# Order of the first two passes and of the draining passes in a two-layer graph kernel on one core

## The chip, the cores and the metric

The kernel runs on one core of a Trainium2 chip (trn2). The metric is the device time of one execution in microseconds (us), as the median of its runs. The engines are TensorE (PE), VectorE (DVE), ScalarE (ACT), GpSimd (POOL) and SyncE (SP), which here only issues DMAs.

## The reference, cut to what matters

128 graphs of 64 nodes with 384 features. Each gets one masked multi-head attention (12 heads of 32) and then two layers of a directed graph network, each stage on the normalised and clipped input, with residuals around both.

```
h = relu(layernorm(x));  x = x + attention(h, adj)        # softmax(q k / sqrt(32) + beta adj, masked) v
h = relu(layernorm(x))
for r in 0, 1:                                           # the two graph layers
    a = softmax(h h' / sqrt(384)) * adj;  a = a / sum(a)
    c = (a above) (h Wl' + bl) + diag(a) (h Ws' + bs) + (a below) (h Wr' + br)
    h = relu(layernorm(c) * g + b)
out = x + h
```

## The kernel before, in words

Four graphs (256 node rows, two tiles of 128 partitions) are one unit u; U = 32 units. The kernel is a software pipeline written out by hand. In pass i every engine serves unit i in the attention, unit i-1 in the first graph layer (letter E), unit i-2 in the second (letter F), and unit i-3 in the output. Passes run from -2 to 34: `iterations` writes -2 to 3 and 30 to 34 out and puts 4 to 29 into a loop. Passes 0 and 1 fill the pipeline. Pass 32 has no attention any more, only E of unit 31 and F of unit 30; pass 33 has only F of unit 31.

All products are done with numbers split into two half-precision parts ("hi" and "lo"), three products for each: ScalarE writes the high half, GpSimd or VectorE the low one. Weights are split once, at the start: ScalarE writes `w_hi` (line 607), VectorE `w_lo` (line 963). Weights 0 to 2 are the attention's, 3 to 5 the first layer's, 6 to 8 the second layer's. They land in buffers that are needed only later.

Each engine works its own list in order, with waits on counting semaphores. TensorE's list in a full pass is:

- queries and keys (line 419, three banks), values (429), the three transposes of F's input (`TF`, line 411), which need E's normalised output of the pass before (ScalarE line 614)
- the first two side products of E (`DE`, line 457), which need the turned input `hT_E`
- attention scores (510), which need the queries moved by DMA into `qx_both`
- similarity of both layers (444), E's self product, all of F's side and self products (`DF`), E's next side product
- the flip of the graph attention (476), the attention's probabilities times values (532), the rest of `DE`, and the contexts `CF` and `CE` (491)

The eight PSUM banks are assigned in `BANKS`. `wait_bank` looks through the list `FILLS` backwards for the last fill of a bank and waits for its reader. The two `DE` self and side fills k = 2 and 3 share bank 0.

VectorE adds biases while it takes `DE` and `DF` out of PSUM (line 1034) into a ring of two buffers `d_full`, forms the contexts' sums (1043), norm statistics (974, 978), score sums and maxima (1053, 1059), the attention's sums and reciprocals (992 to 998) and the output (1090, 1094). ScalarE exponentiates the scores (694, 696), scales the attention (675), writes high halves (636, 639, 649) and clips the output (726). GpSimd subtracts the maxima (872), writes the probabilities' low half (880), low halves of `DE` and `DF` (849), multiplies by the adjacency (834, 840), takes the roots for the norms (814 to 825), writes the first layer's low half `z_nat` (866) and that of the attention's input (858), adds the residual's bias (896) and issues the output's DMA (903). In pass 0 it also scales the bias rows (922).

SP's queue in a full pass: load the residual (321), turn the first layer's input by a DMA transpose (328, `z_nat` to `hT_E`), move the queries (340, four DMAs), load and turn the attention's input (345, 352), copy the values (364), load the adjacency (378), turn the probabilities (389, two DMAs), load the next mask (298), store the residual (397). In pass 0 the bias rows (369, 371) and weights 6 to 8 (302) stand between the values and the probabilities.

GpSimd ends a pass so:

```
                if live(u0):
                    inverse_root("1", u0)
                    first_layer_lo(u0, 0)
                if live(uE):
                    inverse_root("E", uE)
                if live(u0):
                    first_layer_lo(u0, 1)
```

## Time and profile before

| | |
|---|---|
| median of 3 runs | 1268.79 us (1267.3 to 1269.85) |
| the profiled execution, its own time | 1265.7 us |
| its span, first to last instruction | 1264.1 us |
| mean granted TensorE clock | 0.973 of full speed |
| busy share: TensorE, VectorE, ScalarE, GpSimd | 92%, 75%, 58%, 80% |

The rows in the section after next are from one execution. A timeline row gives the start and the length in us, the engine and line, the operation with output and input and a count; brackets at its end give the idle time before it and what ended that. A row of waits gives who waited for whom: the total, how often, and the longest.

### The profile page before, as it was taken

The page shows a single profiled execution, that of the slowest core. Times are in us where ns is not written, and L with a number is a line of the kernel's source. Part 1 is how long each engine was busy: PE and PEld are TensorE (multiplying, and loading weights), DVE is VectorE, ACT ScalarE, POOL GpSimd, SP SyncE. Part 2 cuts the span into 40 slices and gives each one's busy share as a digit, 9 for nine tenths or more (in the row PEclk, how much of TensorE's full clock was granted, in tenths as well). Part 3 has the DMA queues.
Part 4 walks back from the last instruction along what each step waited for, and adds up shares of the span by engine and source line. Part 5 has one row for each costly group of instructions (what it writes and reads, how often), then busy time and mean ns, then how long its engine had stood idle before and what let it go on. Part 6 is the DMA issues. An engine that isn't in the chain of part 4 may idle for free.

```text
span 1264.1 us, 45450 instructions
## 1 busy us (share of the span) xinstructions
PE 1163.3 (92%) x16832; PEld 829.2 (66%) x16832; DVE 949.5 (75%) x2052; ACT 736.4 (58%) x1662; POOL 1011.1 (80%) x1271
## 2 busy tenths in 40 slices
PE   3259999999999999999999999999999999999774
PEld 2247776767777777677777776777777767777442
DVE  3645877778888787788887878888878778877643
ACT  3445565666565666566656565666565656664531
POOL 3556888898888888988888889888888898887743
PEclk9689999999999999999999999999999999999887
DMA  7665655566655555666564556665655566655211
GB/s 201 161 134 117 127 108 120 121 145 133 144 121 126 111 123 120 145 133 143 121 129 111 121 120 145 133 142 121 131 110 120 121 143 134 142 111 113 61 16 25
DMA packets 385404, 154.93 MB, mean 123 GB/s; under 512 B 340304, under 2 KB 377040, under 8 KB 385360
## 3 DMA queue, kind: packets, MB, share of 16 engines
q1 hardware_dynamic: 376656, 141.74, 50.4%
q0 software_dynamic: 8704, 12.58, 6.0%
q8 instruction: 29, 0.48, 0.2%
q14 instruction: 15, 0.12, 0.0%
HBM read 40.25 MB, written 25.17 MB: 52 GB/s over the span
## 4 chain that ended last, share of the span: by engine, by line
PE 87%; DVE 3%; POOL 3%; issue 2%; DMA 2%; ACT 1%; SPq 0%; POOLq 0%; DVEq 0%; ACTq 0%
PE bank L457 31%; PE bank L429 22%; PE bank L419 13%; PE bank L510 5%; PE bank L491 5%; PE bank L532 4%; PE bank L444 3%; PE bank L476 1%; PE bank L411 1%; DMA qx_both<-q_both 1%; DMA hT_E<-z_nat 1%; DVE c_F L1043 1%; DMA hT_A<-h_nat 0%; DVE c_E L1043 0%; POOL p_nat L880 0%
## 5 line engine op out<-in xcount | busy, mean ns | idle before, releaser
L1034 DVE TENSOR_TENSOR d_full<-bank,bias_rows 128x384 f32<-128x384 f32 x256 | 142.2, 555 | 117.6 <-PE bank L457 117.2
L457 PE MATMUL bank<-w_hi,hT_E 128*64 128x384 f16 x1536 | 208.7, 332 | 16.5 <-issue 11.4
L457 PE MATMUL bank<-w_hi,hT_F 128*64 128x384 f16 x1536 | 200.8, 330 | 0.0
L419 PE MATMUL bank<-hT_A,w_hi 128*128 128x256 f16 x1152 | 193.4, 275 | 0.0
L419 PE MATMUL bank<-hT_A,w_lo 128*128 128x256 f16 x576 | 158.9, 276 | 20.0 <-DMA hT_A<-h_nat 18.1
L849 POOL TENSOR_TENSOR d_half_E<-d_full,d_half_E 128x384 f16<-128x384 f32 x128 | 127.7, 1104 | 14.8 <-ACT d_half_E L649 14.5
L457 PEld LDWEIGHTS bank<-w_hi,hT_E 128*64 128x64 f16 x1536 | 98.9, 111 | 58.9 <-issue 33.9
L457 PE MATMUL bank<-w_lo,hT_E 128*64 128x384 f16 x768 | 133.7, 331 | 0.0
L457 PE MATMUL bank<-w_lo,hT_F 128*64 128x384 f16 x768 | 127.7, 328 | 0.3 <-issue 0.3
L849 POOL TENSOR_TENSOR d_half_F<-d_full,d_half_F 128x384 f16<-128x384 f32 x128 | 114.8, 916 | 12.2 <-ACT d_half_F L649 12.2
L457 PEld LDWEIGHTS bank<-w_hi,hT_F 128*64 128x64 f16 x1536 | 87.7, 110 | 54.8 <-issue 20.0
L419 PEld LDWEIGHTS bank<-hT_A,w_hi 128*128 128x128 f16 x1152 | 113.8, 99 | 13.8
L694 ACT ACTIVATE p_nat<-s 128x768 f16<-128x768 f32 x64 | 53.5, 837 | 115.4 <-POOL s L872 115.4
L880 POOL TENSOR_TENSOR p_nat<-s,p_nat 128x768 f16<-128x768 f32 x64 | 104.7, 1654 | 13.8 <-ACT s L696 13.4
L872 POOL TENSOR_TENSOR s<-s,s_max 128x768 f32<-128x768 f32 x64 | 104.7, 1827 | 4.9 <-DVE s_max L1059 4.9
L429 PE MATMUL bank<-w_hi,hT_E 128*128 128x384 f16 x384 | 104.9, 328 | 0.6 <-issue 0.6
L429 PE MATMUL bank<-w_hi,hT_F 128*128 128x384 f16 x384 | 104.7, 328 | 0.0
L649 ACT CAST d_half_E<-d_full 128x384 f16<-128x384 f32 x128 | 63.7, 529 | 67.2 <-DVE d_full L1034 67.2
L429 PE MATMUL bank<-w_hi,hT_A 128*128 128x384 f16 x384 | 98.8, 326 | 0.0
L866 POOL TENSOR_TENSOR z_nat<-z,z_nat 128x384 f16<-128x384 f32 x64 | 58.6, 915 | 50.3 <-ACT z L639 50.3
L896 POOL TENSOR_TENSOR x_res<-x_res,param_rows 128x768 f32<-128x768 f32 x32 | 58.2, 1818 | 49.3 <-DVE y L1094 48.2
L675 ACT ACTIVATE attn<-ea,rden 128x128 f32<-128x128 f32 x128 | 41.0, 390 | 92.0 <-POOL ea L840 72.3
(133 smaller groups left out, 3231.2 us busy)
## 6 DMA issues: line engine op xcount, KB each, us to landing
v_dup<-v_both SPq DMA_DIRECT2D x128, 198.0 KB, 5.5
x_ln<-x SPq DMA_DIRECT2D x32, 384.0 KB, 3.9
x_res<-x SPq DMA_DIRECT2D x32, 384.0 KB, 3.1
qx_both<-q_both SPq DMA_DIRECT2D x128, 96.0 KB, 2.3
out<-x_res SPq DMA_DIRECT2D x32, 384.0 KB, 2.5
out<-y POOLq DMA_DIRECT2D x32, 384.0 KB, 7.0
adj<-adj SPq DMA_DIRECT2D x64, 64.0 KB, 2.4
adjs<-adj SPq DMA_DIRECT2D x31, 128.0 KB, 4.1
```

Source lines behind the costliest of these rows:

```text
L419: last = nc.tensor.matmul(out_ap, wh[:, w, c, m * P:(m + 1) * P], h_[:, c, hh, node0:node0 + nodes], start=(n == 0), stop=(n == 3 * C - 1))
L429: last = nc.tensor.matmul(out_ap, h_[:, c, hh, t * P:(t + 1) * P], wh[:, w, c, :], start=(n == 0), stop=(n == 3 * C - 1))
L457: last = nc.tensor.matmul(out[side * N:(side + 1) * N, 0:D], h_[:, c, hh, at], wh[:, wround(r, which), c, :], start=(n == 0), stop=(n == 3 ...
L491: last = nc.tensor.matmul(ps(g, t)[own, 0:D], aT[:, ah, slot + t, own], d_half[stage_][:, t, gr, dh, :], start=(n == 0), stop=(n == 2))
L510: last = nc.tensor.matmul(dst, qx[qh][:, c * UG + graph, slot:slot + 2, :].rearrange("p h q -> p (h q)"), k_half[kh][:, c, graph * N:(grap ...
L649: nc.scalar.copy(d_half[stage_][:, t, gr, 0, :], d_full[:, of, gr, :])\
L849: nc.gpsimd.tensor_tensor(d_half[stage_][:, t, gr, 1, :], d_full[:, of, gr, :], d_half[stage_][:, t, gr, 0, :], ALU.subtract)\
L866: nc.gpsimd.tensor_tensor(z_nat[:, :, 1, t, :], z1[:, t, :].rearrange("p (c d) -> p c d", c=C), z_nat[:, :, 0, t, :], ALU.subtract).then_i ...
L872: nc.gpsimd.tensor_tensor(rows_of, rows_of, s_max[:, t, :].unsqueeze(2).to_broadcast([P, PAIRS * G, N]), ALU.subtract).then_inc(sem["s_sub ...
L880: nc.gpsimd.tensor_tensor(p_nat[:, t, :, 1:3, :], s[:, t, :, :].rearrange("p a (g k) -> p a g k", g=G), p_nat[:, t, :, 0:4:3, :], ALU.subt ...
L896: nc.gpsimd.tensor_tensor(x_res[:, :, :], x_res[:, :, :], param_rows[:, 0:1, :].to_broadcast([P, T, D]), ALU.add)\
L1034: nc.vector.tensor_tensor(dst, ps(g, 3 * t + which)[:, 0:D], bias_rows[:, r, which // 2, :], ALU.add)\
```

## The change

SP: in pass 0 the bias and weight loads go behind the probabilities' transposes. In pass 1 the queries are moved first, then the first layer is turned, then the residual loaded. TensorE: in pass 1 the scores come before the first layer's products. ScalarE: in pass 1 all queries and keys before the first layer's input, the exponentials before `DE`'s high halves, and the split of weights 6 to 8 there instead of in pass 0; VectorE's part of that split moves with it, to the place ahead of the attention sums. GpSimd: the bias rows are scaled at the start of pass 1; in every pass the second low half of the first layer comes before E's root. In pass 32 (`seam`) every engine does E whole and then F. In pass 33 the output of unit 30 is clipped and issued after the similarity's part. The landing buffers of the weights change, and `d_full`'s waits follow the new order.

```diff
--- before.py
+++ after.py
@@ -70,6 +70,11 @@
+
+FILLS_SEAM = (
+    [("TF", 0), ("TF", 1), ("DE", 0), ("DE", 1), ("U", 0), ("DE", 2), ("DE", 3), ("DE", 4), ("A", 0), ("DE", 5)]
+    + [("CE", 0), ("CE", 1)] + [("DF", k) for k in range(6)] + [("CF", 0), ("CF", 1)]
+)
...
@@ -197,10 +202,10 @@
-        late = chunks_of(*(b[:, :, :].rearrange("p t d -> p (t d)") for b in (c_s["E"], c_s["F"], x1_old, y, z1)))
+        late = chunks_of(*(b[:, :, :].rearrange("p t d -> p (t d)") for b in (c_s["E"], c_s["F"], y, z1, w_space)))
         last = chunks_of(d_half["F"][:, :, :, :, :].rearrange("p t g x d -> p (t g x d)").bitcast(F32),
                          hT["F"][:, :, :, :].rearrange("p c x n -> p (c x n)").bitcast(F32),
-                         d_half["E"][:, :, :, :, :].rearrange("p t g x d -> p (t g x d)").bitcast(F32))
+                         w_space[:, 2:5, :].rearrange("p t d -> p (t d)"))
...
@@ -275,13 +286,13 @@
-        def iterations(eng, body):
+        def iterations(eng, body, seam=None):
             for i in SPECIAL_FIRST:
                 body(i)
             with eng.Fori(*LOOP) as i:
                 body(i)
             for i in SPECIAL_LAST:
-                body(i)
+                (seam if seam is not None and is_last(i - 1) else body)(i)
@@ -312,34 +323,48 @@
...
+                sp.wait_ge(sem["x1_saved"], due("x1_saved", i - 1))
...
+                sp.dma_start(x_res[:, :, :], x_rows(i)).then_inc(sem["xres_in"], 16)
+
+            def turn_first_layer(uE):
+                sp.wait_ge(sem["z_lo"], due("z_lo", uE))
+                sp.nop(nofuse=True)
+                sp.dma_start_transpose(hT["E"][:, :, :, :].rearrange("p c x (t n) -> p (c x t) n", t=T),
+                                       z_nat[:, :, :, :, :].rearrange("p c x t d -> p (c x t d)"))\
+                  .then_inc(sem["hE_turned"], 16)
+            def move_queries(i):
+                sp.wait_ge(sem["q_lo"], due("q_lo", i, 3))
+                sp.wait_ge(sem["q_hi"], due("q_hi", i, 3))
...
+                    sp.dma_start(qx_both[rows_j, :, j, :],
+                                 q_both[rows_j, :, :, :].rearrange("p x c (g q) -> p (x c g) q", q=N))\
+                      .then_inc(sem["qx_moved"], 16)
...
             def body(i):
                 uE, uO, v = i - 1, i - 3, i - 1
...
+                if is_first(uE):
+                    move_queries(i)
+                    turn_first_layer(uE)
+                    load_residual(i)
+                else:
+                    if live(i) and live(i - 1):
+                        load_residual(i)
+                    if live(uE):
+                        turn_first_layer(uE)
+                    if live(i):
+                        move_queries(i)
@@ -363,14 +388,6 @@
-                if is_first(i):
...
-                    for n in range(6, 9):
-                        load_weight(n)
@@ -389,6 +406,14 @@
                         sp.dma_start_transpose(pT[:, t, :, :, :].rearrange("p a g k -> p (a g) k"),
                                                p_nat[:, t, :, :, :].rearrange("p a x k -> p (a x k)"))\
                           .then_inc(sem["p_turned"], 16)
+                if is_first(i):
...
+                    for n in range(6, 9):
+                        load_weight(n)
@@ -553,13 +578,14 @@
                 if live(uF):
                     pe.wait_ge(sem["zE"], due("zE", uF))
                     transposes(i, "TF", "F", c_s["E"], uF)
-                if live(uE):
-                    if is_first(uE):
-                        pe.wait_ge(w_lo_done, 6 * C)
+                if is_first(uE):
+                    scores(i, u0)
+                    pe.wait_ge(w_lo_done, 6 * C)
+                if live(uE):
                     pe.wait_ge(sem["hE_turned"], due("hE_turned", uE))
                     pe.nop(nofuse=True)
                     weigh_sides(i, "DE", "E", 0, 0, range(G))
-                if live(u0):
+                if live(u0) and not is_first(uE):
                     scores(i, u0)
                 if joint_live(v):
                     wait_bank(pe, i, "U", 0)
@@ -594,7 +620,31 @@
...
-            iterations(pe, body)
+            def seam(i):
+                uE, uF, v = i - 1, i - 2, i - 1
+                pe.wait_ge(sem["zE"], due("zE", uF))
+                transposes(i, "TF", "F", c_s["E"], uF)
+                pe.wait_ge(sem["hE_turned"], due("hE_turned", uE))
+                pe.nop(nofuse=True)
+                weigh_sides(i, "DE", "E", 0, 0, range(G))
+                wait_bank(pe, i, "U", 0)
+                pe.nop(nofuse=True)
+                similarity("E", T)
+                pe.wait_ge(sem["tF_lo"], due("tF_lo", uF))
+                pe.wait_ge(sem["tF_hi"], due("tF_hi", uF))
+                pe.nop(nofuse=True)
+                similarity("F", 0).then_inc(filled["U"], 1)
+                weigh_self(i, "DE", "E", 0, 0)
+                weigh_sides(i, "DE", "E", 0, 1, range(G))
+                flip_attention(i, v)
+                weigh_self(i, "DE", "E", 0, 1)
+                context(i, "CE", "E", uE, v, T)
+                for t in range(T):
+                    weigh_sides(i, "DF", "F", 1, t, range(G))
+                    weigh_self(i, "DF", "F", 1, t)
+                context(i, "CF", "F", uF, v, 0)
+
+            iterations(pe, body, seam)
@@ -709,49 +759,65 @@
...
+            def clip(u):
+                act.wait_ge(sem["yb"], due("yb", u))
...
+            def second_layer_hi(u):
+                if is_first(u):
+                    act.wait_ge(w_lo_done, 9 * C)
+                if live(u + 1):
...
             def body(i):
                 u0, uE, uF, uO, v = i, i - 1, i - 2, i - 3, i - 1
-                if live(uE):
-                    relu_split(uE)
-                if live(u0):
+                if is_first(uE):
                     query_key_hi(u0, 0)
                     query_key_hi(u0, 1)
+                    query_key_hi(u0, 2)
+                if live(uE):
+                    relu_split(uE)
+                if live(u0) and not is_first(uE):
+                    query_key_hi(u0, 0)
+                    query_key_hi(u0, 1)
                 if live(uF):
                     norm_apply("E", uF, c_s["E"], c_s["E"], "zE")
-                if live(u0):
+                if live(u0) and not is_first(uE):
                     query_key_hi(u0, 2)
+                if live(u0):
                     value_hi(u0, 0)
-                if live(uO):
-                    act.wait_ge(sem["yb"], due("yb", uO))
-                    nc.scalar.activation(y[:, :, :], y[:, :, :], ACT.Relu).then_inc(sem["clipped"], 1)
+                if live(uO) and not is_last(uF):
+                    clip(uO)
...
+                    second_layer_hi(uF)
...
-                if is_first(uE):
-                    act.wait_ge(w_lo_done, 9 * C)
-                if live(uE):
+                if live(uE) and not is_first(uE):
                     weigh_hi("E", uE, 0)
                 if live(u0):
                     exp_scores(u0, 0)
                     exp_scores(u0, 1)
+                if is_first(uE):
+                    weigh_hi("E", uE, 0)
                 if joint_live(v):
                     similarity_exp(v)
+                if is_last(uF):
+                    clip(uO)
+                if is_first(uE):
+                    split_weights(range(6, 9))
                 if live(uF):
...
@@ -771,10 +837,23 @@
-                if is_first(u0):
-                    split_weights(range(6, 9))
+            def seam(i):
+                uE, uF, uO, v = i - 1, i - 2, i - 3, i - 1
+                relu_split(uE)
+                norm_apply("E", uF, c_s["E"], c_s["E"], "zE")
+                second_layer_hi(uF)
+                clip(uO)
+                weigh_hi("E", uE, 0)
+                similarity_exp(v)
+                weigh_hi("E", uE, 1, (0,))
+                attention_scale(v)
+                weigh_hi("E", uE, 1, (1,))
+                attention_hi(v)
+                weigh_hi("F", uF, 0)
+                weigh_hi("F", uF, 1)
+
+            iterations(act, body, seam)
@@ -866,6 +945,19 @@
+            def second_layer_lo(u):
...
+            def add_output(u):
+
+                pool.wait_ge(sem["x1_saved"], due("x1_saved", u))
+                pool.wait_ge(sem["clipped"], due("clipped", u))
+                pool.dma_start(out_rows(u), y[:, :, :], accum_op=ALU.add).then_inc(sem["stored"], 16)
@@ -888,6 +980,10 @@
+                if is_first(uE):
+                    pool.wait_ge(bias_in, 96)
+                    nc.gpsimd.tensor_scalar(bias_rows[:, :, :, :], bias_rows[:, :, :, :], WS, None, ALU.mult)\
+                        .then_inc(bias_scaled, 1)
...
+                if live(uO) and not is_last(uF):
+                    add_output(uO)
+                if live(uF):
+                    second_layer_lo(uF)
+                if live(uE) and not is_first(uE):
                     weigh_lo("E", uE, 0)
                 if live(u0):
                     subtract_max(u0, 0)
                     subtract_max(u0, 1)
-                if live(u0):
                     probabilities_lo(u0, 0)
                     probabilities_lo(u0, 1)
+                if is_first(uE):
+                    weigh_lo("E", uE, 0)
                 if joint_live(v):
                     weigh_adjacency(v)
-                if is_first(u0):
-                    pool.wait_ge(bias_in, 96)
-                    nc.gpsimd.tensor_scalar(bias_rows[:, :, :, :], bias_rows[:, :, :, :], WS, None, ALU.mult)\
-                        .then_inc(bias_scaled, 1)
+                if is_last(uF):
+                    add_output(uO)
                 if live(uF):
                     weigh_lo("F", uF, 0)
@@ -940,17 +1028,28 @@
                     first_layer_lo(u0, 0)
+                    first_layer_lo(u0, 1)
                 if live(uE):
                     inverse_root("E", uE)
-                if live(u0):
-                    first_layer_lo(u0, 1)
...
+            def seam(i):
+                uE, uF, uO, v = i - 1, i - 2, i - 3, i - 1
+                second_layer_lo(uF)
+                add_output(uO)
+                weigh_lo("E", uE, 0)
+                weigh_adjacency(v)
+                weigh_lo("E", uE, 1)
+                inverse_root("E", uE)
+                weigh_lo("F", uF, 0)
+                weigh_lo("F", uF, 1)
+                inverse_root("F", uF)
+
+            iterations(pool, body, seam)
@@ -1024,11 +1123,16 @@
-                        if stage_ == "F" and t == 0:
-                            dve.wait_ge(sem["d_loE"], due("d_loE", u, 3 + which))
+                        if stage_ == "F" and t == 0 and not is_last(u):
+                            before = u + 1 if is_last(u + 1) else u
+                            dve.wait_ge(sem["d_loE"], due("d_loE", before, 3 + which))
                         if stage_ == "F" and t == 1 and live(u + 1):
                             dve.wait_ge(sem["d_loE"], due("d_loE", u + 1, 1 + which))
-                        if stage_ == "E" and t == 1 and live(u - 1):
+                        if stage_ == "F" and is_last(u):
+                            dve.wait_ge(sem["d_loF"], due("d_loF", u - 1, 2 * t + 1 + which))
+                        if stage_ == "E" and t == 1 and is_last(u):
+                            dve.wait_ge(sem["d_loE"], due("d_loE", u - 1, 3 + which))
+                        elif stage_ == "E" and t == 1 and live(u - 1):
                             dve.wait_ge(sem["d_loF"], due("d_loF", u - 1, 1 + which))
@@ -1105,14 +1209,15 @@
-                if is_first(uE):
-                    dve.wait_ge(bias_scaled, 1)
-                if live(uE):
+                if live(uE) and not is_first(uE):
                     weigh_full("DE", "E", 0, uE, 0, range(2))
                 if live(u0):
                     dve.wait_ge(sem["madd"], due("madd", u0))
                     score_sums(u0, 0)
                     score_sums(u0, 1)
+                if is_first(uE):
+                    dve.wait_ge(bias_scaled, 1)
+                    weigh_full("DE", "E", 0, uE, 0, range(2))
@@ -1125,11 +1230,11 @@
-                if is_first(u0):
-                    split_weights(range(6, 9))
                 if live(uF):
                     weigh_full("DF", "F", 1, uF, 0, range(3))
                     weigh_full("DF", "F", 1, uF, 1, (0,))
+                if is_first(uE):
+                    split_weights(range(6, 9))
                 if joint_live(v):
@@ -1168,7 +1273,26 @@
+            def seam(i):
+                uE, uF, uO, v = i - 1, i - 2, i - 3, i - 1
+                output(uO)
+                weigh_full("DE", "E", 0, uE, 0, range(2))
+                similarity_max(v)
+                weigh_full("DE", "E", 0, uE, 0, (2,))
+                attention_sums(v)
+                weigh_full("DE", "E", 0, uE, 1, (0,))
+                attention_diagonal(v)
+                weigh_full("DE", "E", 0, uE, 1, (1,))
+                attention_lo(v)
+                weigh_full("DE", "E", 0, uE, 1, (2,))
+                add_same("CE", "E", uE, v, T)
+                norm_stats("E", uE, c_s["E"], "c_readyE")
+                for t in range(T):
+                    weigh_full("DF", "F", 1, uF, t, range(3))
+                add_same("CF", "F", uF, v, 0)
+                norm_stats("F", uF, c_s["F"], "c_readyF")
+
+            iterations(dve, body, seam)
```

## Rows read from the trace of the kernel before

**Rows 1.** The page, busy time, share of the span and instructions of each engine.

```profile
PE 1163.3 (92%) x16832; PEld 829.2 (66%) x16832; DVE 949.5 (75%) x2052; ACT 736.4 (58%) x1662; POOL 1011.1 (80%) x1271
```

**Rows 2.** TensorE's waits, 0 to 130 us: us in total, times, longest.

```profile
PE bank L532 <- DMA pT<-p_nat: 22.2, 2, 21.3
...
PE bank L457 <- issue: 6.2, 1, 6.2
PE bank L476 <- ACT attn L675: 5.1, 1, 5.1
PE bank L419 <- DVE hT_full L1153: 1.9, 1, 1.9
```

**Rows 3.** TensorE's waits, 130 to 1150 us.

```profile
PE bank L457 <- issue: 5.5, 24, 0.3
PE bank L457 <- DVE k_lo L1068: 1.0, 1, 1.0
...
PE bank L457 <- DMA hT_E<-z_nat: 0.6, 1, 0.6
```

**Rows 4.** TensorE's waits, 1155 to 1265 us.

```profile
PE bank L411 <- ACT c_E L614: 12.1, 2, 6.1
PE bank L444 <- POOL hT_F L908: 5.0, 1, 5.0
...
PE bank L510 <- DMA qx_both<-q_both: 1.1, 1, 1.1
```

**Rows 5.** Timeline of SP's queue, pass 0: start, us, what.

```profile
47.49 5.05 SPq L389 DMA_TRANSPOSE pT<-p_nat  x2
```

**Rows 6.** Timeline of GpSimd, passes 0 and 1.

```profile
38.73 3.81 POOL L880 TENSOR_TENSOR p_nat<-s,p_nat 128x768 f16<-128x768 f32 x2
47.16 4.11 POOL L922 TENSOR_SCALAR bias_rows<-bias_rows 128x1536 f32<-128x1536 f32 x1 [4.62 <-DMA bias_rows<-biases]
...
82.62 1.47 POOL L872 TENSOR_TENSOR s<-s,s_max 128x768 f32<-128x768 f32 x1 [0.73 <-DVE s_max L1059]
...
85.97 3.42 POOL L880 TENSOR_TENSOR p_nat<-s,p_nat 128x768 f16<-128x768 f32 x2
...
89.88 0.99 POOL L840 TENSOR_TENSOR ea<-m_s,sides 128x384 f32<-128x384 f32 x1
```

**Rows 7.** Chain of waits, pass 1: start us, us, what.

```profile
93.46 2.75 PE bank L532 x96
```

**Rows 8.** Chain of waits in the loop, 500 to 580 us.

```profile
537.16 6.00 PE bank L419 x54
543.16 2.92 PE bank L429 x18
...
546.74 0.19 issue
```

**Rows 9.** Line 328, the turn of the first layer: issue to landing.

```profile
DMA to landing us min/median/max: 3.7/3.8/4.8
```

**Rows 10.** Timeline of VectorE, weight splits of pass 0.

```profile
39.06 3.90 DVE L963 SCALAR_TENSOR_TENSOR w_lo<-c_F,w_hi 128x384 f16<-128x384 f32 x2
...
43.82 1.01 DVE L963 SCALAR_TENSOR_TENSOR w_lo<-y,w_hi 128x384 f16<-128x384 f32 x2
```

**Rows 11.** Timeline of GpSimd, one pass of the loop.

```profile
540.45 0.23 POOL L814 TENSOR_SCALAR ve_E<-mv_E 128x2 f32<-128x2 f32 x1 [0.37 <-DVE mv_E L978]
...
541.76 0.92 POOL L866 TENSOR_TENSOR z_nat<-z,z_nat 128x384 f16<-128x384 f32 x1
```

**Rows 12.** Timeline of SP's queue, the same pass.

```profile
540.51 0.39 SPq L321 DMA_DIRECT2D x_res<-x  x1
542.83 1.47 SPq L328 DMA_TRANSPOSE hT_E<-z_nat  x1
```

**Rows 13.** Timeline of TensorE, pass 33.

```profile
1228.53 1.54 PE L411 MATMUL bank<-ident,c_E 128*128 128x128 f32 x6 [6.07 <-ACT c_E L614]
1235.12 1.17 PE L444 MATMUL bank<-hT_F 128*64 128x64 f16 x36 [5.05 <-POOL hT_F L908]
```

100 lines of the change are left out of this document (42 added, 58 removed).

## The prediction

> **What bounds the kernel now.** I read the page's busy shares first: TensorE is busy 1163.3 us of a span of 1264.1 [rows 1], so at most 100.8 us of its idle time can be won. Then I read TensorE's own waits in three stretches, because passes that are warming up, passes in the loop and passes that drain have different limits. In the first 130 us [rows 2] the reader sees one large hole, 22.2 us before the products of the probabilities (21.3 of it in pass 0), then 6.2 before the first-layer products of pass 1, 5.1 before the transposed attention and 1.9 before the second query bank. Between 130 and 1150 us [rows 3] TensorE waits only 7.1 us in all. After 1155 us [rows 4] it waits 12.1 us for the normalised first layer at the start of passes 32 and 33, 5.0 for the low half of the second layer's input, and 1.1 for moved queries. The middle is bound by TensorE; the two ends are bound by chains of latency. A change of order can win only in these holes.
>
> The sum is made against the profiled execution, 1265.7 us (span 1264.1 and 1.6 around it). The median of the three runs, 1268.8, is 3.1 above it, and the predicted number is carried over to that median.
>
> **Part A, passes 0 and 1.** Before, the queue of SP holds six bias loads and nine weight loads ahead of the two transposes of pass 0's probabilities: these are issued only at 47.5 [rows 5], although GpSimd had the probabilities at 42.54 [rows 6]. They now go behind. In pass 1 the second half of the probabilities is ready at 89.39 [rows 6] and TensorE starts on them at 93.46 [rows 7], 4.1 later. So pass 0's products start at 42.54 + 4.1 = 46.6 and not at 54.5: 7.9 earlier. VectorE, which had stood at the last weight splits, is free by then (its splits of the first-layer weights end at 45.3), so the 1.9 before the second query bank [rows 2] goes too.
>
> From there, pass 1: products 2.7, queries and keys 6.0, values 2.9 [rows 7, 8], and some 0.4 at the low clock, so the values end near 58.7. ScalarE now turns all three query banks before it normalises the first layer of graph pair 0: it ends that at about 59.0, GpSimd's low half at 59.9. SP moves the queries first (ready 54.6, landed 60.1), so the scores run 60.1 to 62.4, in a stretch in which TensorE would wait. The turned first layer lands 3.8 after its issue [rows 9], TensorE starts it near 64.1.
>
> GpSimd carries the chain now. After 59.9: 1.8 for the next attention input, 4.1 for scaling the biases (before at 47.2, when nothing waited for it [rows 6]; now ahead of everything in pass 1), 1.8 for the residual's bias, so the maxima are subtracted from 67.6 on. The span from there to the end of the second low half was 82.62 to 89.39, 6.8 [rows 6], which gives 74.4; the moved first-layer low halves are 1.8 more, the adjacency product and its three sides 1.5, end 77.7. The last weights are split in the same place: nine on ScalarE at 0.45, 74.2 to 78.2, and VectorE behind them ahead of its attention sums. Bounds for VectorE's nine: 0.5 each when alone, and 1.95 each while GpSimd works on the scores [rows 10]. The first would end at 78.7, tied to ScalarE; the second at 91.8. GpSimd is busy for only 3 of these microseconds and then waits itself, so I take four splits in those 3 and the other five at 0.5: 79.9. Sums and reciprocal 1.1, scaling 0.7, transpose 0.5: pass 1's products of probabilities at 82.3 instead of 93.46 [rows 7]. **Part A gives 11.2**, with 9 to 14 for its own error; with the upper bound it would give nothing.
>
> The slow splits of rows 10 lie beside GpSimd's subtraction and low halves. The Trainium skill has a rule for it (SBUF — State Buffer, the section on engine ports): GpSimd and a VectorE operation with two SBUF inputs share one pair of ports under an exclusive lock, held for a whole instruction. The splits have two SBUF inputs, and the trace agrees: four of them took the time of four GpSimd instructions. By the rule the move into pass 1 is paid only as long as GpSimd has work, which is the value taken above.
>
> **Part B, every pass: the second low half of the first layer ahead of the first-layer norm's root on GpSimd.** In a pass of the loop GpSimd idles 0.37 and then does four small operations (540.45 to 541.76) before this half [rows 11]; SP issues the transpose at 542.83 [rows 12]. With its input at 540.3, the half now ends at 541.2 and the transpose goes out 1.6 earlier. The loads issued just before it now overlap it more: landing was 3.8 in the median and 4.8 at worst [rows 9], so I reckon 1.6 less 1.0.
> Is it worth anything? In the loop the chain of waits has 0.19 of "issue" after the three transposes and before the first-layer products [rows 8], and the waits have 24 such, 5.5 us [rows 3]. The releaser isn't named. But 542.83 + 3.8 is 546.63, and 0.3 from landing to the first matmul gives 546.93, the time seen. The passes outside the loop whose transpose landed earlier against TensorE's end show no gap. I take it that this gap is the landing, and that it goes: **5.5**. The same edit takes away the 1.0 and 0.6 of passes 3 and 30 [rows 3], and, as SP issues the queries behind this transpose, the 1.1 of pass 31 [rows 4] and 0.8 of the same kind in pass 2: **3.5**. Cost: the root ends 0.7 later. What waits for it is ScalarE's normalisation, which ends at 543.9 where TensorE needs it at 546.1; the cover is the values' 2.9 [rows 8]. If that were gone, it would cost at most 0.7 a pass.
>
> **Part C, passes 32 and 33.** Before, both passes start with 6 us of waiting for the norm of their predecessor's first layer [rows 4, 13], because first and second layer end together. Now pass 32 does the first layer whole, then the second. Its TensorE work is the same; new are a wait of 0.9 for the self bank (two fills of one bank follow each other) and one of 0.6 for the transposed attention, and the turned first layer comes 2 earlier, for the same end at 1222.4. The norm then has nine microseconds of second-layer products as cover: ready at 1222.2, so pass 33's transposes start at 1222.4 and not at 1228.53 [rows 13]. The next wait stays: the low halves of the second layer need the other layer's root first (its context ends at 1222.4, sum and statistics 2.4, root 0.9, three halves 2.4), so the similarity starts at 1228.0 instead of 1235.12 [rows 13]. The rest of pass 33 is as before; the output that moves behind the adjacency product puts 1.3 on GpSimd where it has 1.2 of idle. **Part C gives 7.1**, between 5 and 8.6: the lower end if the output's move or the moved additions delay the second-layer halves, the upper if the 4.8 of idle no longer drops the clock to its lower level, as 5.0 did.
>
> **Sum:** 11.2 + 5.5 + 3.5 + 7.1 = 27.3. 1265.7 - 27.3 = 1238.4, and with the 3.1 of the median 1241.5.
>
> **Rivals.** (1) The loop's gap is TensorE's own issue and not the landing. For: the profile says "issue", and 24 of them lie in the loop. Against: the pair of flipped attention and probabilities, with more waits behind a transpose as short, shows none. It gives back 5.5: 1247.0. Chance 0.2.
> (2) The weight splits of pass 1 are held for longer than reckoned, rows 10's 1.95 each, and nearly all of part A goes into the wait before the flip, which is 5.1 now [rows 2] and would be 20. For: the chain there has no slack, and I have already let it grow to 10. Against: GpSimd has nothing to do after 77.7. 1252.7. Chance 0.12.
> (3) The drain isn't shortened, since another wait ends last in pass 33 at the old distance: 1248.6. Chance 0.08.
> (4) Slower than before: the turned first layer meets the load of the residual, which would be issued 0.3 ahead of it and not 2.3 [rows 12], in all 28 full passes. The gap of rows 3 is at zero slack, the transpose starts 1.6 earlier; so with a landing of over 5.2 the passes get longer, and against the 19.4 won elsewhere (parts A and C and pass 2 and 31) the break-even is 0.7 more, 5.9. At a landing of 6.5 it is 28 x 1.3 = 36 lost, 1285. For: the worst landing was 4.8, beside that load [rows 9]. Against: no row reaches 5. Chance 0.03.
> The skill's DMA: Bandwidth & Descriptors (Issuing engines are not separate DMA queues) says that all DMAs run on the same 16 engines and interleave; by it alone a later landing is expected, and how much later no row at this distance shows.
> (5) Nothing measurable: gains and new waits cancel. 0.03.
> The forecast has the rest, 0.54.
>
> **How the numbers follow.** Forecast alone: 1236 to 1246 from the bounds of A and C. The range takes in (1) and (3) and reaches (2): 1235 to 1252. Two per mille, 2.5 us, is about what a measurement of this kernel can tell from nothing. Only (4) is slower, 0.03, and (5) the same, 0.03; with 0.01 more each for what I haven't seen, faster is 0.92, same 0.04, slower 0.04.
>
> **What would show it.** In the profile after: probabilities' transposes of pass 0 issued near 40.6, TensorE on them near 46.6, scores of pass 1 before its first-layer products, a wait of about 10 before the flip, pass 1's products of probabilities near 82; in the loop no gap between the three transposes and the first-layer products and a period of 35.9 instead of 36.1; one 6 us wait for the first-layer norm instead of two, with 29 from the last similarity to the end. I am wrong if the period stays, if the flip of pass 1 comes after 86, or if the residual load makes the turned layer land over 5 us after issue.

## The result and the profile after

The changed kernel takes 1255.2 us (median of four runs, 1254.21 to 1257.74) beside 1268.05 for the kernel before: ratio 0.9901, 95% interval 0.9881 to 0.9921. It is faster by 12.9 us where 27.3 were forecast, and outside the range. The profiled execution took 1254.2 us, with a span of 1252.6; that of before took 1265.7, 11.5 more, and the table of stretches below is made on these two.

The first row of the page, and TensorE's waits in the three stretches that answer to [rows 2 to 4] (us in total, times, longest):

```profile
PE 1168.4 (93%) x16832; PEld 825.6 (66%) x16832; DVE 961.3 (77%) x2052; ACT 733.1 (59%) x1662; POOL 1022.7 (82%) x1271
```

```profile
PE bank L557 <- DMA pT<-p_nat: 13.1, 1, 13.1
PE bank L501 <- ACT attn L725: 10.1, 1, 10.1
...
PE bank L469 <- POOL hT_F L952: 2.4, 11, 0.3
PE bank L482 <- DMA hT_E<-z_nat: 0.7, 2, 0.4
PE bank L482 <- issue: 0.4, 2, 0.2
...
PE bank L436 <- ACT c_E L664: 6.4, 1, 6.4
PE bank L469 <- POOL hT_F L952: 4.9, 1, 4.9
PE bank L501 <- ACT attn L725: 1.9, 1, 1.9
```

The reader is to see two things. The ends look as forecast: a hole of 13.1 for 21.3, one of about 10 ahead of the transposed attention, and one wait for the first-layer norm instead of two. In the middle the listed gap ahead of the first-layer products is nearly gone (0.4 for 5.5), but a new waiter is there: the similarity of the second layer waits eleven times for GpSimd's low halves.

The waits don't show where the time went; the starts of the passes do. A pass starts with the first query matmul. These rows of TensorE's timeline are the starts of passes 7 and 30 after, and then before (start, us, what); those of passes 2 and 31 are read in the same way:

```profile
271.32 0.28 PE L444 MATMUL bank<-hT_A,w_lo 128*128 128x256 f16 x1
1110.46 0.28 PE L444 MATMUL bank<-hT_A,w_lo 128*128 128x256 f16 x1
```

```profile
284.45 0.28 PE L419 MATMUL bank<-hT_A,w_lo 128*128 128x256 f16 x1
1114.57 0.28 PE L419 MATMUL bank<-hT_A,w_lo 128*128 128x256 f16 x1
```

| stretch | before | after | won | forecast |
|---|---|---|---|---|
| to the start of pass 2 | 101.95 | 91.56 | 10.4 | 11.2 |
| pass 2 to 7 | 182.50 | 179.76 | 2.7 | 2.8 |
| pass 7 to 30, 23 passes | 830.12 | 839.14 | **-9.0** | 4.5 |
| pass 30 to 31 | 37.20 | 36.00 | 1.2 | 0.6 |
| pass 31 to the end | 112.3 | 106.1 | 6.2 | 8.2 |
| sum | | | 11.5 | 27.3 |

(Forecast: the loop's 5.5 and the 3.5 of part B are put where their rows lie, 4.5 of the 5.5 between pass 7 and 30.) From pass 7 on a pass takes 36.48 us where it took 36.09. The row of passes 7 to 29 makes 13.5 of the error of 15.8.

**What changed in a pass of the loop.** GpSimd's timeline at the root of the input norm after, then VectorE's beside it (last bracket: idle before, and what ended it):

```profile
808.68 1.79 POOL L928 TENSOR_TENSOR d_half_F<-d_full,d_half_F 128x384 f16<-128x384 f32 x2
810.56 0.37 POOL L893 TENSOR_SCALAR ve<-mv 128x2 f32<-128x2 f32 x1
811.01 0.49 POOL L896 TENSOR_SCALAR neg_mean<-mv 128x2 f32<-128x2 f32 x1
811.46 0.72 POOL L899 TENSOR_TENSOR rstd<-ve,half_power 128x2 f32<-128x2 f32 x1
```

```profile
810.49 0.16 DVE L1105 TENSOR_TENSOR diag<-diag_sum,rden 128x4 f32<-128x4 f32 x1
810.59 0.30 DVE L1183 TENSOR_SCALAR madd<-adj 128x256 f32<-128x256 f32 x1
810.93 0.48 DVE L1186 SCALAR_TENSOR_TENSOR madd<-adj,beta_col,madd 128x256 f32<-128x256 f32 x1
```

The same root in a pass of the loop before:

```profile
817.75 0.22 POOL L814 TENSOR_SCALAR ve<-mv 128x2 f32<-128x2 f32 x1
818.05 0.37 POOL L817 TENSOR_SCALAR neg_mean<-mv 128x2 f32<-128x2 f32 x1
818.25 0.72 POOL L820 TENSOR_TENSOR rstd<-ve,half_power 128x2 f32<-128x2 f32 x1
```

From the first operation of the root to the power it is 0.90 now and 0.50 before (0.90 and 0.54 in the mean of the 23 passes): two operations on two elements a partition take longer while VectorE builds the next mask. GpSimd's busy time in a pass went from 31.20 to 31.60, and its idle time is 4.89 in both and only round trips to the other engines. Its waits over five passes, 600 to 780 us:

```profile
POOL z_nat L945 <- ACT z L689: 9.4, 10, 1.6
POOL x_res L992 <- DVE y L1198: 8.2, 5, 1.6
POOL p_nat L972 <- ACT s L746: 2.5, 5, 0.5
POOL ve L893 <- DVE mv L1077: 0.9, 4, 0.2
```

None of these waits is for TensorE. So GpSimd goes round a **ring** of its own work and of round trips that start and end with it; an extra 0.4 there is 0.4 a pass, whatever TensorE does. That was theory 1. It has two rivals: the new start or drain puts the loop in another phase (theory 2), or the turned first layer, now closer behind the residual's load, sets the period.

### The profile page after: what moved, and what is told of

Its sections match the earlier page's. It is cut to its first block and busy times, and to the rows that moved or that the text cites. A ratio compares the mean times of both kernels' runs of the same rounds, so it can differ in the third digit from the quotient of the medians.

```text
span 1252.6 us, 45451 instructions
## 1 busy us (share of the span) xinstructions
PE 1168.4 (93%) x16832; PEld 825.6 (66%) x16832; DVE 961.3 (77%) x2052; ACT 733.1 (59%) x1662; POOL 1022.7 (82%) x1271
## 5 line engine op out<-in xcount | busy, mean ns | idle before, releaser
L482 PE MATMUL bank<-w_lo,hT_E 128*64 128x384 f16 x768 | 130.9, 329 | 0.0
L482 PEld LDWEIGHTS bank<-w_hi,hT_E 128*64 128x64 f16 x1536 | 94.6, 111 | 51.2 <-issue 23.5
L699 ACT CAST d_half_E<-d_full 128x384 f16<-128x384 f32 x128 | 63.5, 528 | 60.1 <-DVE d_full L1138 59.9
```

Of the source, the lines that this page charges most:

```text
L482: last = nc.tensor.matmul(out[side * N:(side + 1) * N, 0:D], h_[:, c, hh, at], wh[:, wround(r, which), c, :], start=(n == 0), stop=(n == 3 ...
L699: nc.scalar.copy(d_half[stage_][:, t, gr, 0, :], d_full[:, of, gr, :])\
```

## The experiments

Each of the twelve kernels was timed beside the kernel before on the same chip. "Span" is the profiled execution from its first to its last instruction, "pass" is the mean from the start of pass 7 to that of pass 30 in it, "drain" from the start of pass 31 to the end.

| kernel | median us | ratio (95%) | span | pass | drain |
|---|---|---|---|---|---|
| before | 1265.8 to 1268.1 | 1 | 1264.1 | 36.09 | 112.3 |
| after | 1255.2 | 0.9901 (0.9881 to 0.9921) | 1252.6 | 36.48 | 106.1 |
| e1 old root order | 1254.5 | 0.9889 (0.9867 to 0.9910) | 1251.1 | 36.09 | 109.7 |
| e2 only root order | 1266.9 | 0.9988 (0.9975 to 1.0001) | 1266.7 | 36.45 | 109.2 |
| e3 input root later | 1271.1 | 1.0019 (1.0005 to 1.0033) | 1270.9 | 36.97 | 105.7 |
| e4 output later | 1240.7 | 0.9779 (0.9756 to 0.9801) | 1239.1 | 35.90 | 105.5 |
| e5 e4 with old order | 1256.8 | 0.9913 (0.9893 to 0.9934) | 1255.9 | 36.28 | 109.1 |
| e6 input root earlier | 1253.3 | 0.9886 (0.9865 to 0.9908) | 1250.2 | 36.35 | 105.7 |
| e7 small mask | 1245.1 | 0.9823 (0.9803 to 0.9844) | 1243.1 | 36.09 | 105.4 |
| e8 bias without wait | 1286.6 | 1.0155 (1.0134 to 1.0176) | 1285.0 | 37.60 | 106.6 |
| e9 start only | 1260.5 | 0.9930 (0.9906 to 0.9954) | 1255.2 | 36.09 | 113.8 |
| e10 start and order | 1257.6 | 0.9906 (0.9889 to 0.9923) | 1256.2 | 36.41 | 111.0 |
| e11 e4 and a drain edit | 1240.7 | 0.9773 (0.9753 to 0.9792) | 1239.4 | 35.89 | 105.2 |
| e12 e11 and e6 | 1250.1 | 0.9858 (0.9835 to 0.9880) | 1248.9 | 36.29 | 104.8 |

**e1 and e2: which part of the change makes the pass longer.** In the body of GpSimd; e1 takes the changed kernel and undoes this, e2 takes the kernel before and does only this:

```
                     first_layer_lo(u0, 0)
+                    first_layer_lo(u0, 1)
                 if live(uE):
                     inverse_root("E", uE)
-                if live(u0):
-                    first_layer_lo(u0, 1)
```

> The changed kernel with one part undone: GpSimd does the first layer's root between the two low halves again, as before the change. Theory 1 (GpSimd's own ring of work and round trips is what sets the period from pass 7 on, and the new order made it 0.4 us longer): the loop goes back to about 36.1 us a pass, which gives 22 x 0.39 = 8.6 us back and costs 1 to 2 us in passes 2 to 6, so the profiled time is near 1246 and the ratio to the kernel before near 0.984. Theory 2 (the longer period comes with the new start or drain, for instance with the phase in which the engines enter the loop, and not with the order of the root): the period stays at 36.5 and the time at 1252 or above.

> The kernel before with one part of the change alone: both low halves of the first layer ahead of the first layer's root on GpSimd. Theory 1: the loop settles at about 36.5 us a pass after a few short passes, which loses 8 to 9 us against 36.1 and wins some 3 us in the first passes and 1 at the end: 1265.7 plus 4, ratio 1.003. Theory 2: the loop is 36.1 or shorter and the kernel is faster by 3 us or more. The recorded prediction expected 9 us less.

The periods came as theory 1 has them: 36.09 with the old order, 36.45 with the new one alone. Theory 2 falls, since the longer pass comes with the order under either start and either drain (e9 and e10 below repeat it: 36.09 and 36.41). But e1's total missed: 1251.1 and not 1246, because against the changed kernel its drain is 3.5 longer and its pass 30 is 1.4 longer. So the order that costs 9 in the loop gives some of it back at the end, which I had put down to the drain's own edits. e2's total missed too, by less: a ratio of 0.9988 for 1.003.

**e7: what stretches GpSimd's ring.** The mask of the next pass, in the loop, on one element a partition (the rest of the mask stays that of an earlier pass); the second mask operation is cut in the same way:

```
+                at = slice(None) if isinstance(u, int) else slice(0, 1)
-                nc.vector.tensor_scalar(madd[:, :, :], adj0[:, :, :], ...
+                nc.vector.tensor_scalar(madd[:, at, at], adj0[:, at, at], ...
...
```

> The changed kernel with the two mask operations of VectorE cut to one element a partition in the loop (the adjacency mask is then that of an earlier pass for all but one element, so the scores' masks are wrong). Order and waits are as in the changed kernel. Theory 1 with its cause (the small operations of the input norm's root are held by the mask operations, which read two SBUF operands or share the port): the root's first two operations go from 0.37 and 0.49 to 0.22 and 0.23, the ring is 0.4 shorter, the period 36.1, the profiled time near 1244. If they stay long, or the period stays at 36.48, the cause is another.

Order, waits and counts of instructions are those of the changed kernel, and the pass is 36.09, the span 1243.1. GpSimd's root in it:

```profile
805.33 0.22 POOL L893 TENSOR_SCALAR ve<-mv 128x2 f32<-128x2 f32 x1
805.63 0.23 POOL L896 TENSOR_SCALAR neg_mean<-mv 128x2 f32<-128x2 f32 x1
```

The power follows at 805.83, 0.50 after the first again. This shows the cause: the whole of the 0.39 is GpSimd held by the mask. The small mask also spares VectorE 0.4 a pass, but that isn't what shortened the pass: GpSimd's idle time, its waits for VectorE among it, is 4.88 for 4.89, and its busy time fell from 31.60 to 31.21. The rival of the transfer falls as well, since the turned first layer lands 4.5 after its issue in the median in both kernels. The run shows something else too. Even unheld, the ring with the new order is 36.09, no shorter than the pass before. The 0.2 of gap ahead of the first-layer products could be taken away and not one microsecond of the loop be won.

**e4 and e5: relieving the ring.** e4 moves the issue of the output's DMA on GpSimd; e5 is e4 with the old root order.

```
-                if live(uO) and not is_last(uF):
+                if live(uO) and not live(u0) and not is_last(uF):
                     add_output(uO)
...
                     inverse_root("1", u0)
+                if live(uO) and live(u0):
+                    add_output(uO)
+                if live(u0):
                     first_layer_lo(u0, 0)
```

> The changed kernel with GpSimd's issue of the output's DMA (1.3 us) moved from ahead of the second layer's low halves to the 1.6 us in which GpSimd waits for ScalarE's normalised layer. Theory 1: the ring is shorter by 0.6 to 0.8, so it no longer binds and TensorE's own work does, 35.87 a pass: 22 x 0.6 = 13 us less, about 1239.5 profiled, ratio 0.980. If a transfer or TensorE sets the period, nothing changes: 1252.

> The kernel with the output's issue moved (e4) and, of the change, the order of the root undone. Theory 1a (two loops bound the period: GpSimd's ring, and in the old order a loop through TensorE's contexts, the first layer's statistics, its root, the low half behind it and the turned layer): relieving the ring does nothing for the second loop, the period is 36.0 to 36.1 with the gap of 0.2 ahead of the first-layer products, some 1246 profiled. Theory 1b (the ring alone was the bound before the change too, and the gap only showed it): 35.9 a pass, within 2 us of e4's 1239.

e4 came out as forecast, 1239.1, and is the fastest kernel here with e11. GpSimd's timeline where it waited 1.6 for ScalarE before, and TensorE's waits between 300 and 1130 us:

```profile
846.49 1.29 POOL L959 DMA_DIRECT2D out<-y  x1 [0.54 <-issue]
847.56 2.10 POOL L945 TENSOR_TENSOR z_nat<-z,z_nat 128x384 f16<-128x384 f32 x2
```

```profile
PE bank L482 <- issue: 0.7, 3, 0.2
PE bank L454 <- issue: 0.4, 1, 0.4
```

The issue sits in time that was a wait, and TensorE is the bound of the middle for the first time: 1.1 us of waits in 830, and a mean pass of 35.90 where no pass from 2 on of any kernel here is shorter than 35.81.

In e5 the pass is 36.28, and TensorE's waits over the same stretch are nearly all of one kind. Below is GpSimd's wait for the statistics of the first layer, ahead of its root:

```profile
PE bank L482 <- DMA hT_E<-z_nat: 8.4, 18, 0.8
```

```profile
POOL ve_E L893 <- DVE mv_E L1081: 8.6, 23, 0.4
```

So 1b falls: with the old order the relieved ring doesn't help, since a second loop runs through the contexts, the first layer's statistics, its root, the low half behind it and the turned layer. This loop can be measured. The first-layer products start 9.87 after the start of a pass before, 10.04 in e5 and 9.67 in e4 (means over passes 8 to 29), and from there to the next pass it is 26.2 in all three: the pass is as long as this way says. In the old order nothing on it has slack: the statistics are there at 3.20, GpSimd waits for them in every pass, the low half ends at 5.59, the transpose is issued at 5.74 and lands 3.79 later, and TensorE waits for that.

1a is right in kind and missed the size (1255.9 for 1246). The second loop is 0.17 longer in e5 than before: 0.14 of it is a later landing of the turned layer (3.93 for 3.79), 0.03 lies ahead of its issue. The output's issue, which now stands ahead of the root, doesn't hold the root up, since GpSimd waits 0.37 for the statistics there; why the landing is later is open. Before the change both loops were near 36.1, one hidden behind the other. Shortening the second alone gives nothing: e7 shows it. That shortening the ring alone gives nothing either is argued from e5, where the second loop is itself a little longer.

**e3 and e6: the same root in other places.** e3 puts it behind `weigh_lo("F", uF, 1)` and `weigh_lo("E", uE, 1, (0,))`, e6 ahead of `weigh_lo("F", uF, 0)`:

```
 e3                                      e6
-    inverse_root("0", i + 2)           +    inverse_root("0", i + 2)
     weigh_lo("F", uF, 1)                    weigh_lo("F", uF, 0)
     weigh_lo("E", uE, 1, (0,))         -    inverse_root("0", i + 2)
+    inverse_root("0", i + 2)
```

> The changed kernel with GpSimd's root of the input norm moved behind the two low halves that followed it, so that it no longer lies beside VectorE's two mask operations. Theory 1 with its price: these small operations took 0.86 us in the slow passes and 0.54 before, so the ring is 0.3 shorter, the period from pass 7 on near 36.15, 22 x 0.33 = 7 us less: about 1245 profiled, ratio near 0.984. If a transfer (the turned first layer meeting the residual load) sets the period instead, nothing changes: 1252.

> The changed kernel with GpSimd's root of the input norm one step earlier, ahead of both low halves of the second layer's products; its statistics are there since 6 us. It leaves the mask operations of VectorE, and unlike in e3 the low halves that follow have nothing to wait for. Theory 1: the root's small operations are back at 0.22 and 0.23, 0.3 to 0.4 less a pass, unless the low halves, which now lie beside the mask, are stretched instead: period 36.1 to 36.5, 1244 to 1252 profiled. If small operations of GpSimd don't count, nothing changes.

e3 is a miss by 26 us, and a useful one. The root is unheld, as expected, and yet the pass is 0.49 longer. GpSimd's timeline in e3:

```profile
825.18 1.98 POOL L928 TENSOR_TENSOR d_half_F<-d_full,d_half_F 128x384 f16<-128x384 f32 x2 [0.33 <-ACT d_half_F L699]
827.47 0.91 POOL L928 TENSOR_TENSOR d_half_E<-d_full,d_half_E 128x384 f16<-128x384 f32 x1 [0.31 <-ACT d_half_E L699]
828.47 0.22 POOL L893 TENSOR_SCALAR ve<-mv 128x2 f32<-128x2 f32 x1
```

The root had filled time in which ScalarE, which had the attention to scale and then its transpose to move, made the high halves. Without it GpSimd waits there twice, 0.64 in all and 0.2 more in stretched halves. e6 lands inside its range (36.35), and shows the other face of the lock. VectorE beside four low halves of GpSimd in a row:

```profile
809.66 0.70 DVE L1105 TENSOR_TENSOR diag<-diag_sum,rden 128x4 f32<-128x4 f32 x1
...
810.60 1.02 DVE L1186 SCALAR_TENSOR_TENSOR madd<-adj,beta_col,madd 128x256 f32<-128x256 f32 x1
```

Now VectorE's operations with two SBUF operands are held, 0.16 to 0.70 and 0.48 to 1.02, and GpSimd's ring pays less: its busy time in a pass is 31.46, against 31.60 in the changed kernel and 31.21 in e7.

**e8: GpSimd's own wait taken away.** The wait for VectorE's output (1.65 a pass) guards no data: what GpSimd writes behind it, `x_res`, VectorE doesn't read for the output.

```
-                    if live(uO):
-                        pool.wait_ge(sem["yb"], due("yb", uO))
                     pool.wait_ge(sem["xres_in"], due("xres_in", u0))
```

> The changed kernel without GpSimd's wait for VectorE's output (1.65 us a pass) ahead of the residual's bias; nothing of the data needs it. Theory 1: if the ring is the bound, the period falls by as much as the bias, run beside VectorE's output operations, isn't stretched: by 0.6 if the two hold each other in full, when TensorE's own 35.87 is reached; 1239 to 1246 profiled. If they hold each other for longer than the wait was, the period rises: over 1252.

The loss case of the expectation. GpSimd's timeline in e8, and VectorE's:

```profile
812.06 2.12 POOL L989 TENSOR_TENSOR x_res<-x_res,param_rows 128x768 f32<-128x768 f32 x1
816.66 1.29 POOL L959 DMA_DIRECT2D out<-y  x1 [2.49 <-ACT y L764]
```

```profile
812.43 2.69 DVE L1195 SCALAR_TENSOR_TENSOR y<-y,rstd_F,param_rows 128x384 f32<-128x384 f32 x2
```

The pair of output operations takes 2.69 where it took 1.13, and the bias 2.12 for 1.82. ScalarE can clip the output only 1.5 later, and GpSimd, which had skipped a wait of 1.65, stands 2.49 before the next instruction in its queue. 0.84 more of waiting and 0.3 more of work make the 1.12 by which the pass is longer than in the changed kernel. The wait had kept the two engines apart.

**e9 and e10: the start and the drain priced alone.** e9 is the changed kernel with the old root order and the drain as before; e10 keeps the new order.

```
         def is_last(u):
-            return isinstance(u, int) and u == U - 1
+            return False
```

> Of the change, the edits to passes 0 and 1 alone (the drain as before, GpSimd's root order as before). The loop should be that of before, 36.1 a pass, and all of the gain lie ahead of pass 2: 10.4 in the trace of the changed kernel, 11.2 in the prediction. So 1255.3 profiled, ratio 0.992. If the new start put the engines into another phase that costs time later, the loop would be longer than 36.1.

> The changed kernel with the drain's edits undone (passes 32 and 33 run as before). Parts of the drain as so far seen: from the first matmul of pass 31 to the end 112.3 before, 109.6 with the edits of the drain alone, 109.3 with the root order alone, 106.1 with both. If they add up, this kernel has 109.3 from pass 31 on and ends near 1255.7; the recorded prediction's 7.1 for the drain's edits would make it 1259.7.

e9: 1255.2, as expected; the start alone is worth 10.95 at pass 2, and nothing of it is lost up to pass 30. Its median lies higher than its profile, and its runs spread from 1255.5 to 1264.7, for a reason that is open. e10: 1256.2 for 1255.7, not the 1259.7 of the forecast's price; the hit is in part luck, since its drain is 111.0 for 109.3 and its loop 1.6 shorter than the changed kernel's. The drains don't add up at first sight (e9's is 1.5 longer than that of before), but after each of the two holes of the drain TensorE comes back at its lower level for a while, and how long varies. The first-layer side products of pass 32 behind the first hole, in e9 and in e2 (stretch, us, busy time of PE, PEld, DVE, ACT, POOL, granted clock, DMA share, GB/s):

```profile
1188.30:1193.90 5.60, 5.59 (x50) 3.81 (x52) 0.56 (x1) 3.22 (x7) 4.16 (x5) 0.55 0.53 72
```

```profile
1201.70:1206.00 4.30, 4.26 (x49) 3.12 (x51) 0.56 (x1) 3.92 (x8) 3.08 (x5) 0.72 0.30 23
```

The same matmuls take 5.6 at a granted clock of 0.55 and 4.3 at 0.72; at 2.4 GHz they take 3.1 (0.5 is 1.2 GHz). Without the products behind the two holes the drains are 103.3 (before), 103.1 (e9), 100.6 (e2), 100.6 (e10), 99.1 (e1) and 96.6 (after). Now everything adds: the root order is worth 2.5 to 2.7 in the drain, and the drain's edits 4.0 to 4.2, in either company.

**e11 and e12: going further.** e11 is e4 with one side product of pass 32 ahead of the transposed attention, e12 is e11 with the root of e6.

```
                 weigh_sides(i, "DE", "E", 0, 1, range(G))
+                weigh_sides(i, "DF", "F", 1, 0, (0,))
                 flip_attention(i, v)
...
-                    weigh_sides(i, "DF", "F", 1, t, range(G))
+                    weigh_sides(i, "DF", "F", 1, t, range(1 - t, G))
```

> The kernel with the output's issue moved (e4), and in pass 32 one of the second layer's side products (1.6 us of TensorE) moved ahead of the transposed attention, where TensorE waits 1.9 us. Everything behind it waits for TensorE until pass 33, so 1.5 less: 1237.6 profiled, within a measurement's error of e4. If the second layer's products have something else to wait for, nothing or a loss.

> The kernel of e11 (output's issue later, one side product of pass 32 earlier) with the root of the input norm one step earlier as in e6, which alone took 0.12 off the ring. In e4 TensorE waits for nobody in the loop (1.1 us in 830), so the ring has slack already: Theory 1 expects no more than 1 us, 1238 to 1240 profiled. A further fall by 3 us or more would say that GpSimd still bounds the loop at 35.9.

e11 took the 1.9 down to 0.4 and got 0.4 of wait elsewhere; its drain is 0.4 shorter than e4's where 1.5 were expected, and the median is the same. e12 is a miss: some 10 us slower than e11, with the pass at 36.29. What e6 had taken from GpSimd it had loaded on VectorE, and in the relieved kernel that seems to be what binds. GpSimd's waits from 300 to 1130 us in e12 have two rows that answer to it (in e4 they were 2.1 in 3 and 0.3 in 2), and TensorE's one:

```profile
POOL d_half_E L929 <- ACT d_half_E L700: 6.9, 22, 0.3
POOL ve L894 <- DVE mv L1081: 5.3, 23, 0.2
```

```profile
PE bank L482 <- DMA hT_E<-z_nat: 8.1, 17, 0.8
```

That VectorE's held mask operations are the start of this chain is read from the two timelines and wasn't tried by itself.

## Why the prediction was wrong, point by point

**"The middle is bound by TensorE."** This is the step that failed. The busy shares and the short waits [rows 1, 3] were read as a bound. Yet 36.09 a pass was not TensorE's own time: e4 shows that to be 35.8 to 35.9. Two loops, both near 36.1, set the pace: GpSimd's ring, and the one that runs through TensorE's contexts, VectorE, GpSimd and the turned layer. TensorE saw of them only a gap of 0.2. The Trainium skill (Perfetto Trace Analysis, Identifying the Most-Contended Engine) calls the engine with the highest occupancy the most contended one, but says that for TensorE the busy share of the matmuls is no good measure and that of the weight loads is to be taken, with the share of its peak rate. The trace agrees as far as it goes: the weight loads are busy 66% and GpSimd 80% [rows 1], and it is GpSimd's ring that set the period after the change.

**Part B, "this gap is the landing", "it goes": 5.5.** The gap was the landing (e1 brings 4.5 us of it back, 21 times) and it went. It was worth nothing: GpSimd's ring stood right behind it at 36.09 (e7). The step "Cost: the root ends 0.7 later", with the values' 2.9 as cover, looked for the price at ScalarE and TensorE. The price lay on GpSimd's own queue. The idle 0.37 of [rows 11] (0.29 in the mean) went, but a wait of 0.28 for ScalarE's second half came in its place. VectorE's mask, which had started 0.29 after GpSimd's root, started 0.03 after it, and so lay on its first two operations. 0.39 x 23 = 9.0. Sign and size of this term were wrong; forecast for the same passes was 4.5. In the other passes this part was near: 2.8, 0.6 and 1.1 were forecast for passes 2 to 6, pass 30 and pass 31, and 2.7, 1.2 and 1.3 measured; but the order alone, with the old start, wins only 0.7 of the 2.7 (e2). The transpose is issued 4.80 after the start of a pass for 5.74 before (means over passes 8 to 29), 0.9 earlier and not 1.6, and lands 0.75 later. Taken whole, with its gains at both ends, the edit of this order was to win 9.0 and lost 1.5 in the profiled executions (e1 against the changed kernel; the medians, 1254.5 and 1255.2, hardly differ).

**Part A, 11.2.** It gave 10.4, with the chain as told: transposes issued at 40.30 (40.6), TensorE on them at 45.96 (46.6), scores at 60.11 (60.1) ahead of the first-layer products at 65.28 (64.1; the turned layer landed 5.2 after its issue and not 3.8, and the chain didn't wait for it), low halves of the scores done at 74.64 (74.4), products of pass 1's probabilities at 83.63 (82.3). The weight splits, my uncertain term, ended at 81.45 for 79.9:

```profile
74.82 4.28 DVE L1062 SCALAR_TENSOR_TENSOR w_lo<-d_half_F,w_hi 128x384 f16<-128x384 f32 x4 [2.42 <-ACT w_hi L657]
79.03 1.01 DVE L1062 SCALAR_TENSOR_TENSOR w_lo<-hT_F,w_hi 128x384 f16<-128x384 f32 x2
79.97 1.48 DVE L1062 SCALAR_TENSOR_TENSOR w_lo<-w_space,w_hi 128x384 f16<-128x384 f32 x3
```

Four took 1.07 each beside GpSimd and five 0.5 each. The division into four and five was right; GpSimd, though, had work for 4.1 us there and not for 3, so the four took 4.3; that is 1.3 of the 1.5 by which the splits ended late, and the products of pass 1's probabilities are 1.3 late for it.

**Part C, 7.1.** Too high. Passes 31 to 33 gave 6.2 where 1.1 and 7.1 were forecast, 2 less. The mechanism is as told: pass 33's transposes start 71.2 after pass 31 where it was 76.8, the next wait stays. Mis-sized were the wait for the transposed attention, 1.9 for 0.6, and the clock behind the holes, which cost 0.5 more than before instead of giving something back; 0.3 is a longer wait for the norm. The upper end, a clock that stays up in pass 33, didn't come: the granted clock was 1.0 in the first part of the 4.9 of idle (1218.6 to 1221.2) and 0.5 from 1221.4 to 1227.9. The comparison with "5.0" was also misread: before, the clock stood at 0.5 already at 1228.5, ahead of that wait and behind the one of 6.07. Where the 1.9 comes from is read from these rows of VectorE and ScalarE and wasn't tried by itself:

```profile
1199.95 1.34 DVE L1094 SCALAR_TENSOR_TENSOR den<-esum,easum 128x4 f32<-128x4 f32 x1
```

```profile
1202.06 0.51 ACT L699 CAST d_half_E<-d_full 128x384 f16<-128x384 f32 x1 [3.47 <-DVE d_full L1138]
1202.47 1.27 ACT L725 ACTIVATE attn<-ea,rden 128x128 f32<-128x128 f32 x4
```

A sum over four elements takes 1.34 beside GpSimd's three sides; what is queued behind it reaches ScalarE late, and ScalarE takes its queue in order. And of the 6.2, 2.6 is the root order's work, as e2 and e10 show: the 1.3 in pass 31, and 1.3 from the earlier turn, which I had counted under part C. The drain's edits alone gave 4.0 to 4.2, and the clock took the 0.5 back.

**Rivals.** (1) is nearest in time and was for another reason: the gap is not TensorE's issue. (2) and (3) didn't come. (4) didn't either: the landing of the turned layer went from 3.7/3.8/4.8 [rows 9] to

```profile
DMA to landing us min/median/max: 4.1/4.5/5.2
```

0.7 later in the median, and the transpose was issued early enough to pay for it. (The 19.4 of that rival leaves out the 0.8 of pass 2; its break-even stays near 0.7.) Missing was the rival that came true: the next bound of the loop at the same height, on GpSimd. "I am wrong if the period stays" was the right thing to watch.

## What to carry to other kernels

Before you price a gap, measure the loops beside it: follow the other engines once round a pass, from one instruction to the same one in the next, adding work and round trips, and see which are as long as the pass. A gap of 0.2 on the busiest engine may be the visible end of a loop, with another right behind it; it is worth only the distance to the next loop. And when order changes who runs beside whom, look for pairs of GpSimd and VectorE instructions that now meet: against the changed kernel, moving work into time that was a wait (e4) won 14 us, and taking away a wait that kept two engines apart (e8) lost 31.

## What the runs showed of the hardware

Operations on 2 to 4 elements a partition are not small when they meet the other engine: GpSimd's 0.22 became 0.49, VectorE's 0.16 became 0.70 and its sum 1.34. Which of the two engines is held depends on how the two meet: in the changed kernel GpSimd's root is held by the mask, in e6 the second mask operation by GpSimd's low halves. The first mask operation, which has one SBUF operand, can hold GpSimd too: GpSimd's 0.37 before lies beside it alone, and in e7, where both mask operations are cut, the same instruction takes 0.23. By the Trainium skill (SBUF — State Buffer, Who interferes with whom) VectorE's two-operand instructions and its two-port modes, which tensor_scalar can enter, take the pair of ports that GpSimd uses, for a whole instruction, and whoever issues first holds it. The traces agree in kind, with the numbers above.

After 6 us of idle TensorE came back at a granted clock of 0.5, and the same matmuls behind the hole then took up to 1.3 us more in one kernel than in another (e9 and e2). Differences of 1 us in a drain with such holes say nothing until this is taken out.
